# Attention's transposes moved from TensorE to DMA, a third early output group, and a reordered front

### What does this kernel compute?

```python
x = x + layernorm(attn(layernorm(x), Wq, Wk, Wv, Wo))
x = x + layernorm(ffn(layernorm(x), base_W, router_W, lora_A, lora_B))

# attn: x (2, 4096, 4096) f32; 32 query heads of 128, one key head and one value head (128)
Q = (x @ Wq.T).reshape(B, S, 32, 128).transpose(0, 2, 1, 3); K = x @ Wk.T; V = x @ Wv.T
Qr = Q * cos + rotate_half(Q) * sin; Kr = K * cos + rotate_half(K) * sin
# windows of 512 keys, one every 256: a = sigmoid(Qr_w @ Kr_w.T / sqrt(128)); w = (a / a.sum(-1)) @ V_w
# where two windows overlap: out = (1 - alpha) * older + alpha * newer, alpha = linspace(0, 1, 256)
return out.transpose(0, 2, 1, 3).reshape(B, S, 4096) @ Wo.T

# ffn: base layer, and the best 2 of 8 low-rank experts (rank 16)
rw = top2 of softmax(x @ router_W.T), normalised
return x @ base_W.T + 2 * sum_e rw_e * (x @ lora_A[e]) @ lora_B[e]
```

### What does the change do?

The transposes of the attention become DMA transposes on SyncE's queue, two for each step, which write `attn_T` themselves; the copies of ScalarE go with them. The PSUM bank that they used takes a third early output group, and the last four steps hold 22 matmuls of early groups each, for 15. In the front the weights of keys, values and the first two heads are loaded in f32 on SyncE's queue between the x tiles and cast by GpSimd; keys and values share a bank and run apart from each other; the first query units run tile by tile, as the table `FRONT` has it, and their rotary step on VectorE follows `FRONT_ROPE`. A small activation ahead of the first sigmoid uses its function once.

```diff
+FRONT = {0: [("k", 0)], 1: [("k", 1), ("v", 0), ("v", 1)], 2: [("k", 2), ("v", 2), (0, (0, 1, 2))],
+         3: [(0, (3,)), (1, None)], 4: [(4, (0,)), (5, (0,))], 5: [(2, None), (4, (1,)), (5, (1,))],
+         6: [(3, None), (4, (2,)), (5, (2,))], 7: [(4, (3,)), (5, (3,))], 8: [(6, None)], 9: [(7, None)]}
+
+FRONT_ROPE = {5: (0, 1), 7: (2,), 8: (3,), 9: (4, 5), 10: (6,), 11: (7,)}
...
-GAPS_END = [3, 3, 2, 2, 1, 1, 2, 1]
+GAPS_END = [4, 4, 2, 3, 2, 2, 3, 2]
...
-BK = [6, 7, 0, 1, 2, 3, 4, 5]
+BK = [6, 7, 5, 0, 1, 2, 3, 4]
...
+    wst = [sb(f"wst{i}", (128, D), F32, (R2 + 49152, W0 + 16384)[i]) for i in range(2)]
...
+    def q_bank(u):
+        return ps[(6, 7, 6, 7, 4, 5, 4, 5)[u]] if u < 2 * NQF else ps[6 + (u & 1)]
...
+        def w_stage(n):
+            if n >= 2:
+                e.wait_ge(s_wc, n - 1)
+            src = (wk_p[:, :], wv_p[:, :], wq_p[0:128, :], wq_p[128:256, :])[n]
+            e.dma_start(out=wst[n & 1][:, :], in_=src).then_inc(s_wst[n & 1], 16)
+
         x_tile(0)
+        w_stage(0)
         x_tile(1)
+        w_stage(1)
         e.dma_start(out=coso_s[:, :], in_=cos_o[:, :]).then_inc(s_rope, 16)
         e.dma_start(out=sino_s[:, :], in_=sin_o[:, :]).then_inc(s_rope, 16)
         x_tile(2)
-        e.dma_start(out=cosh_s[:, :], in_=cos_h[:, :]).then_inc(s_rope, 16)
-        e.dma_start(out=sinh_s[:, :], in_=sin_h[:, :]).then_inc(s_rope, 16)
+        w_stage(2)
+        x_tile(3)
+        w_stage(3)
+        for k in range(4, 7):
+            x_tile(k)
+        e.dma_start(out=cosh_s[:, :], in_=cos_h[:, :]).then_inc(s_ropeh, 16)
+        e.dma_start(out=sinh_s[:, :], in_=sin_h[:, :]).then_inc(s_ropeh, 16)
...
-        for k in range(3, NTX):
+        for k in range(7, NTX):
             x_tile(k)
+
+        for i in range(NSTEP):
+            hp, c = i // 4, i % 4
+            e.wait_ge(s_bl, 4 * (i + 1))
+            for h in range(2):
+                e.dma_start_transpose(
+                    out=attn_T[:, 2 * hp + h, 256 * c:256 * c + 256].rearrange("p (a b) -> p a b", a=2),
+                    in_=bl[i & 1][:, h, :, :].rearrange("p a b -> p (a b)")).then_inc(s_tr[i & 1], 16)
...
-        e.wait_ge(s_x[0][1], x_at(0))
-        e.dma_start(out=wk_s.rearrange("p a b -> p (a b)"), in_=wk_p[:, :]).then_inc(s_wkv, 16)
-        e.dma_start(out=wv_s.rearrange("p a b -> p (a b)"), in_=wv_p[:, :]).then_inc(s_wkv, 16)
-        for h in range(NQF):
-            e.wait_ge(s_x[h & 1][1], x_at(h + 2))
-            head(h)
+        for n in range(4):
+            dst = (wk_s, wv_s, wq_s[0], wq_s[1])[n]
+            e.wait_ge(s_wst[n & 1], 16 * (n // 2 + 1))
+            e.tensor_copy(dst.rearrange("p a b -> p (a b)"), wst[n & 1][:, :]).then_inc(s_wc)
+        e.wait_ge(s_wc, 4)
+        head(2)
+        head(3)
+        e.wait_ge(s_x[1][0], x_at(NTX - 1))
+        e.wait_ge(s_x[1][1], x_at(NTX - 1))
         for h in range(4, H):
             e.wait_ge(s_q, last_unit(h - 4) + 1)
             head(h)
-            if 6 <= h < 30 and h % 3 == 0:
-                x_copy(h // 3 - 2)
+            if h >= 9 and h % 3 == 0:
+                x_copy(h // 3 - 3)
...
+        def keys(k):
+
             e.wait_ge(s_t1e, 4 * (k + 1))
-            if k == 0:
-                e.wait_ge(s_wkv, 32)
+            e.wait_ge(s_wc, 1)
             if k >= 2:
-                e.wait_ge(s_kfree, k - 1)
                 e.wait_ge(s_ve, k - 1)
             for d in range(32):
-                e.matmul(kb[:, 0:128], wk_s[:, d, :], ln_of(d, k), start=(d == 0), stop=(d == 31))
-                m = e.matmul(vb[:, 0:128], ln_of(d, k), wv_s[:, d, :], start=(d == 0), stop=(d == 31))
+                e.matmul(ps[2 + (k & 1)][:, 0:128], wk_s[:, d, :], ln_of(d, k), start=(d == 0), stop=(d == 31))
+                yield
+
+        def values(k):
+            e.wait_ge(s_wc, 2)
+            for d in range(32):
+                m = e.matmul(ps[2 + (k & 1)][:, 128:256], ln_of(d, k), wv_s[:, d, :],
+                             start=(d == 0), stop=(d == 31))
...
+        def q_tiles(u, tiles):
+
+            h, f = UNITS[u]
+            if tiles[0] == 0:
+                if f == 0:
+                    e.wait_ge(s_wc, 3 + h)
+            for t in tiles:
+                k = 4 * f + t
+                e.wait_ge(s_t1e, 4 * (k + 1))
+                for d in range(32):
+                    m = e.matmul(q_bank(u)[:, 128 * t:128 * t + 128], wq_s[h % 4][:, d, :], ln_of(d, k),
+                                 start=(d == 0), stop=(d == 31))
+            if t == 3:
+                m.then_inc(s_q)
...
         for k in range(NTX + 1):
-            g = kv(k - 1) if k >= 1 else iter(())
+            g = keys_values(k - 1) if k >= 4 else iter(())
...
-            if k >= 4:
-                fill(front, 32)
+            for u, tiles in FRONT.get(k, ()):
+                if u == "k":
+                    fill(keys(tiles), 33)
+                elif u == "v":
+                    fill(values(tiles), 33)
+                elif tiles is None:
+                    fill(q_units(UNITS[u:u + 1]), 33)
+                else:
+                    q_tiles(u, tiles)
...
-        def at_transposes(i):
-            e.wait_ge(s_bl, 4 * (i + 1))
-            if i >= 1:
-                e.wait_ge(s_ate, i)
-            for h in range(2):
-                for qh in range(2):
-                    n = 2 * h + qh
-                    m = e.transpose(psb[5][:, n * 128:(n + 1) * 128], bl[i & 1][:, h, qh, :], identB[:, :])
-            m.then_inc(s_at)
...
-        def o_first_two():
+        def o_first_three():
             for d0, d1 in ((0, 16), (16, D_EARLY)):
-                yield from o_early(0, d0, d1)
-                yield from o_early(1, d0, d1)
+                for t in range(3):
+                    yield from o_early(t, d0, d1)
...
-            if i >= 1:
-                at_transposes(i - 1)
...
-        fill(rest, 2 * D_EARLY)
-
-
-        fill(o_early(2), D_EARLY)
-        at_transposes(NSTEP - 1)
+        fill(rest, 3 * D_EARLY + 1)
+
+
         fill(o_early(3), D_EARLY)
-        e.wait_ge(s_ate, NSTEP)
+        for p in range(2):
+            e.wait_ge(s_tr[p], 16 * NSTEP)
...
-            if 5 <= k:
-                if uf < 2 * NQF:
-                    q_rope(uf)
-                    uf += 1
-        while uf < 2 * NQF:
-            q_rope(uf)
-            uf += 1
+            for u in FRONT_ROPE.get(k, ()):
+                q_rope(u)
...
             if h == 0 and i >= 2:
-                e.wait_ge(s_at, i - 1)
+                e.wait_ge(s_tr[i & 1], 32 * (i // 2))
...
-        for k in range(NTX + 1):
+        for k in range(NTX + 2):
...
+            if k >= 2:
+
+                e.wait_ge(s_kfree, k - 1)
+                e.activation(out=v1[:, XO[k - 2], 1:129], in_=ps[2 + (k & 1)][:, 128:256],
+                             func=AF.Copy).then_inc(s_ve)
...
-        def at_evict(i):
-            hp, c = i // 4, i % 4
-            e.wait_ge(s_at, i + 1)
-            e.activation(out=attn_T[:, 2 * hp:2 * hp + 2, 256 * c:256 * c + 256],
-                         in_=psb[5][:, 0:512].rearrange("p (h q) -> p h q", h=2),
-                         func=AF.Copy).then_inc(s_ate)
...
+        e.activation(out=lnv[0][:, :], in_=eps_s[:, :], func=AF.Sigmoid)
```

More of the change, by code:

```diff
@@ L192, in build_program @@
     s_rope = sem("s_rope")
+    s_ropeh = sem("s_ropeh")
     s_one = sem("s_one")
     s_x = [[sem(f"s_x{b}{p}") for p in range(2)] for b in range(2)]
-    s_wkv = sem("s_wkv")
+    s_wst = [sem("s_wst0"), sem("s_wst1")]
+    s_wc = sem("s_wc")
     s_w = [sem(f"s_w{i}") for i in range(6)]
@@ L225, in build_program @@
     s_bl = sem("s_bl")
-    s_at = sem("s_at")
-    s_ate = sem("s_ate")
+    s_tr = [sem("s_tr0"), sem("s_tr1")]
     s_pmm = sem("s_pmm")
@@ L263, in w_head @@
     def w_head(h):
-        return 16 * (h // 4 + 1)
+        return 16 * (h // 4 + (h % 4 >= 2))
+    def q_bank(u):
+        return ps[(6, 7, 6, 7, 4, 5, 4, 5)[u]] if u < 2 * NQF else ps[6 + (u & 1)]
     def w_piece(p):
-        return 16 * ((8 if p % 6 < 4 else 0) + p // 6 + 1)
+        return 16 * ((7, 7, 8, 8, 0, 0)[p % 6] + p // 6 + 1)
     def last_unit(h):
@@ L305, in sync_body @@
         e.wait_ge(s_xb, 16 * NT)
-        e.wait_ge(s_at, NSTEP)
+        for p in range(2):
+            e.wait_ge(s_tr[p], 16 * NSTEP)
         residual(0)
@@ L398, in q_units @@
                 u = UNIT_AT[(h, f)]
-                bank = ps[6 + (u & 1)]
-                if u >= 2:
-                    e.wait_ge(s_qf, u - 1)
+                bank = q_bank(u)
+                if u in (2, 3) or u >= 6:
+                    e.wait_ge(s_qf, u - 5 if u in (8, 9) else u - 1)
                 if f == 0:
-                    e.wait_ge(s_w[h % 4], w_head(h))
-                if u in (0, NQF):
+                    e.wait_ge(s_wc, 3 + h) if h < 2 else e.wait_ge(s_w[h % 4], w_head(h))
+                if u < 2 * NQF:
                     e.wait_ge(s_t1e, 16 * (f + 1))
@@ L430, in t1_fill @@
             m.then_inc(s_t1)
```

(68 more changed lines are left out.)

### Where does the old version spend its time?

One profiled execution on the slowest core, in us unless ns is written; L12 is line 12 of the kernel. 1 busy time (PEld: TensorE's weight loads), 2 busy tenths in 40 slices (PEclk: granted clock), 3 DMA queues, 4 the chain that ended last, 5 costly groups with the idle time before them and its releaser, 6 DMA issues.

```text
span 1727.6 us, 27476 instructions; the slowest of 8 cores (1720.6 to 1727.6 us)
## 1 busy us (share of the span) xinstructions
PE 1642.7 (95%) x10320; PEld 880.1 (51%) x10320; DVE 734.2 (42%) x1879; ACT 565.8 (33%) x828; POOL 61.5 (4%) x120
## 2 busy tenths in 40 slices
PE   3699999999999999989999999999899999999996
PEld 2576455555555555544444444444564444444764
DVE  3687577677677767762011100117620100111155
ACT  3555444444444444451011100116640100110155
POOL 0000000000000000000000000000000000000000
PEclk9899999999999999999999999999999999999998
DMA  9957343544444422226844444446926444443468
GB/s 247 248 189 164 45 75 64 83 75 67 75 81 67 81 50 50 50 50 130 146 74 73 76 80 80 82 73 202 204 84 119 83 74 76 77 76 74 77 223 312
DMA packets 28448, 183.80 MB, mean 106 GB/s; under 512 B 3616, under 2 KB 4640, under 8 KB 9248
## 3 DMA queue, kind: packets, MB, share of 16 engines
q0 software_dynamic: 15936, 113.35, 38.7%
q1 hardware_dynamic: 12384, 68.71, 11.8%
HBM read 270.23 MB, written 33.55 MB: 176 GB/s over the span
## 4 chain that ended last, share of the span: by engine, by line
PE 88%; DMA 5%; DVE 4%; issue 1%; ACT 1%; DVEq 0%; SPq 0%; ACTq 0%; POOLq 0%
PE ps_all L407 25%; PE ps_all L509 23%; PE ps_all L628 19%; PE ps_all L487 5%; PE ps_all L471 5%; DMA xst<-x_ext 3%; PE ps_all L690 3%; DMA wp<-base_p 2%; PE ps_all L673 2%; PE ps_all L699 2%; PE ps_all L441 1%; PE ps_all L442 1%; PE ps_all L428 1%; DVE y L853 1%; PE ps_all L499 1%
## 5 line engine op out<-in xcount | busy, mean ns | idle before, releaser
L407 PE MATMUL ps_all<-ln1T,wq 128*128 128x512 bf16 x2048 | 522.4, 379 | 1.4 <-DVE rt L739 1.4
L509 PE MATMUL ps_all<-wp,attn_T 128*128 128x512 bf16 x2048 | 450.1, 380 | 1.0 <-DVE rt L739 1.0
L959 ACT ACTIVATE sig<-ps_all,kbias_s 128x512 bf16<-128x512 f32 x384 | 256.0, 686 | 277.5 <-PE ps_all L471 274.5
L628 PE MATMUL ps_all<-wp,ln2T 128*128 128x512 bf16 x1536 | 342.5, 380 | 4.2 <-DMA wp<-base_p 3.4
L509 PEld LDWEIGHTS ps_all<-wp,attn_T 128*128 128x128 bf16 x2048 | 199.5, 98 | 237.4 <-issue 2.0
L407 PEld LDWEIGHTS ps_all<-ln1T,wq 128*128 128x128 bf16 x2048 | 193.0, 98 | 201.4 <-issue 4.4
L628 PEld LDWEIGHTS ps_all<-wp,ln2T 128*128 128x128 bf16 x1536 | 149.6, 98 | 182.5 <-issue 5.9
L880 DVE BATCH_NORM_STATS2 bnz<-zt 128x6 f32<-128x512 bf16 (+1 forms) x56 | 36.3, 655 | 298.5 <-ACT zt L1028 298.5
L988 ACT ACTIVATE y<-ps_all 128x512 bf16<-128x512 f32 x64 | 37.9, 597 | 343.4 <-PE ps_all L509 343.4
L813 DVE BATCH_NORM_STATS2 bny_a<-y 128x6 f32<-128x512 bf16 x32 | 21.9, 692 | 291.8 <-ACT y L988 291.7
L471 PE MATMUL ps_all<-q,kT 128*128 128x512 bf16 x384 | 135.5, 380 | 4.1 <-ACT sig L959 2.4
(11 more groups left out here) (104 smaller groups left out, 1198.2 us busy)
## 6 DMA issues: line engine op xcount, KB each, us to landing
wq<-wq_p POOLq DMA_DIRECT2D x32, 1024.0 KB, 10.6
wp<-wo_p POOLq DMA_DIRECT2D x32, 1024.0 KB, 9.5
wp<-base_p POOLq DMA_DIRECT2D x32, 1024.0 KB, 8.4
xst<-x_ext SPq DMA_DIRECT2D x24, 1024.0 KB, 12.6
out<-ost SPq DMA_DIRECT2D x32, 512.0 KB, 3.0
xb_scratch<-x_ext POOLq DMA_DIRECT2D x8, 1024.0 KB, 18.7
xre<-xb_scratch SPq DMA_DIRECT2D x8, 1024.0 KB, 6.8
x_scratch<-y SPq DMA_DIRECT2D x8, 1024.0 KB, 10.3
```

Source lines behind the costliest of these rows:

```text
L407: m = e.matmul(bank[:, :], wq_s[h % 4][:, d, :], ln1T[:, d, 512 * f:512 * (f + 1)], start=(d == 0), stop=(d == 31))
L509: m = e.matmul(ps[BK[t]][:, :], attn_T[:, d, t * 128:(t + 1) * 128], wp_s[p % 6][:, d % 8, :], start=(d == 0), stop=(d == 31))
L628: m = e.matmul(b_bank(s, t)[:, :], ln2T[:, d, t * 128:(t + 1) * 128], wp_s[p % 6][:, d % 8, :], start=(d == 0), stop=False)
L959: e.activation(out=sig[i & 1][:, j, :], in_=ps[n % 3], func=AF.Sigmoid, scale=SCALE, bias=kbias_s[:, c * 6 + j:c * 6 + j + 1]).then_inc(s_sig)
```

### What were the times without the change?

| | before |
|---|---|
| time, median of 3 runs | 1730.68 us |
| the profiled execution's own time | 1729.31 us |
| its span, slowest core | 1727.6 us |
| PE busy | 1642.7 us (95%) |
| VectorE, ScalarE busy | 734.2 us (42%), 565.8 us (33%) |
| DMA queues of GpSimd (q0) and SyncE (q1), share of 16 engines | 38.7%, 11.8% |

### Did it help?

Run time went up by 2.9%.

| | before | after |
|---|---|---|
| time, median | 1730.66 us | 1779.29 us |
| ratio to before, 95% interval | | 1.0289 [1.0224, 1.0353] |
| the profiled execution's own time | 1729.31 us | 1774.49 us |
| its spans, all cores | 1720.6 to 1727.6 us | 1726.5 to 1772.9 us |
| first scores start, mean of 8 cores | 178.2 us | 184.5 us |

The change made the kernel slower by 2.2 to 3.5%. The last three rows are worked out from the first and last start of three lines on each core. The front ends 6 us later, the attention is 25 us longer in the mean and 45 us on the slowest core, core 4 (601.6 us before), and the output projection gives 4 us back. The cores, 7 us apart before, are now 46 us apart.

A forecast was written before the change was run, and what follows sets the result against it. The prediction took TensorE to bound the kernel where the change acts, except at the start, where full DMA engines set the pace. Gains of 11 + 14 + 4 = 29 us off 1730.7 gave 1702 us, range 1686 to 1720.

The forecast's parts named there:

- the other terms: Forecast gains besides the DMA transposes' price: front 11 us, TensorE's transposes in the attention 14 us, third early group 4 us.
- the 29 of the sum: Total forecast gain over front and attention: 11 + 14 + 4 = 29 us of 1730.7.
- The step that failed: Attention: 128 DMA transposes, two a step, were to cost nothing within a step of some 9.4 us.
- The way to the other side: Attention: DMA transposes of 6 us set a 12 us step, 166 us longer, about 1870 us; slower by over 2%: 0.06.
- Attention, 14 us for TensorE's transposes: Attention: 256 transposes leave TensorE, at 0.056 us each, all on the path, gaining 14 us.
- The third early group, 4 us: Attention's last steps: a third early group fills most of 5.8 us idle before the weighted sums, gaining 4 us.
- Front, 11 us from query work in the early hole: Front: query units 0 and 1 fill about 28 us of TensorE idle between 20 and 80 us, gaining 11 us.

### Why was the prediction wrong?

The kernel took 1779 us where 1702 were forecast, because the attention's DMA transposes get stuck behind other transfers of the same core. That is the main cause, 57.6 of the 77 us, and it is shown by one move. With the eight f32-to-bf16 copies of x issued in the output projection, not beside the attention's weight loads, the changed kernel took 1721.7 us, 57.6 us less than 1779.3. The same move in the kernel before changed nothing (ratio 0.9995), and the DMA transposes alone, put into the kernel before, took 1776.9 us. The rest is in the other terms: with the copies moved the change was worth 9 us, not the 29 of the sum.

**The step that failed** is the price of the DMA transposes, put at nothing: as the buffer is wanted only in the step after next, a step of some 9.4 us was said to let two of them "take up to that long for nothing". The allowance fits: with landings of up to 10.2 us nothing waited. The typical transpose fits into it (median 3.6 us to landing), but not every one does. They were priced as if the DMA engines did nothing else, though the attention has weight loads all along and eight copies. Where a copy is issued right beside two heads' weights, a transpose landed up to 26.9 us after its issue. The buffer of the blend has two places, so VectorE then stood still, 48.4 us in all on the slowest core, in seven places. TensorE waited for VectorE at the weighted sums and the query units, 48.0 us, against 5.8 us with the copies moved; its mean granted clock was 0.92 from 180 to 400 us and 0.96 from 400 to 600 us, against 0.98 and 1.00 with the copies moved, and the same matmuls took 12 us longer.

**The way to the other side** was seen in the right place, and as the wrong thing: transposes slow enough to set the pace of every step, 166 us. They are quick, and a few of them come late. The forecast had no term for lateness, and so gave slower by over 2% a chance of 0.06. The trace before gave the question, not the answer: from 400 to 600 us its DMA engines were 0.47 busy while TensorE was busy 199.10 of 200 us, as nothing in the attention waited for a DMA.

**What holds them up** is how much GpSimd's queue has under way beside them. With each copy moved some 19 us behind the weights of its pair of heads, still in the attention, the kernel took 1736 us, and the slowest core's wait fell to 17.0 us, its longest landing to 17.8 us. With the copies out of the attention, and only weight loads beside the transposes, the longest landing on the slowest core was 10.2 us and nothing waited; with the front's rotary steps one step earlier as well it was 12.8 us, with 4.7 us of waiting. On the eight cores of the changed kernel 126 of the 1,024 transposes took over 10 us to land: 125 of them beside a copy and a head's weights, one beside weights alone, none beside a copy alone.

With each copy cut in two, so that it has 240 packets more and smaller ones, the kernel took 1782 us: the size of the copies' packets is not it. The Trainium skill, "DMA: Bandwidth & Descriptors", section "Issuing engines are not separate DMA queues", says that transfers of all issuing engines run on the same 16 DMA engines and mix there; the trace agrees, with the seven late transposes of the chain landing 12 to 27 us after their issue behind GpSimd's transfers. The packet records show how: the two queues' packets start about one for one (16 and 16 in 5 us beside a copy of 32 KB packets), and a transpose has 256 of them. A late one lands about when the transfers beside it are through: six of the seven landed within 0.8 us of the copy or the load beside them. That taking turns is the whole reason is not shown (single packets of a load took up to 13.3 us, for 0.62 us in the median), and whether a transpose of fewer packets would land sooner was not tried.

**Attention, 14 us for TensorE's transposes: right, by this reckoning.** With the copies moved, the attention took 593.1 us in the mean of the cores, for 601.3 before. It holds 28 more early matmuls of some 0.216 us, 6.0 us: so 14.1 us came off.

**The third early group, 4 us: wrong, nearly nothing.** VectorE kept the weighted sums waiting 5.3 us on every core before and 3.5 to 6.9 us with the copies moved, in waits of 1.5 us at the longest, so little was filled. The work only moved: 6.0 us more in the attention, 4.5 us less behind it (442.9 us for 447.4). No run has the third group alone; what is measured is both terms together, 12.6 us where 18 were forecast.

**Front, 11 us from query work in the early hole: right up to 80 us, then given back, and more.** From 20 to 80 us TensorE on core 4 was busy 45.0 us, 34.4 before: 10.6 us gained. Then it ran into VectorE. In before it was busy for all of 80 to 170 us. Now VectorE waits 22.0 us for TensorE's values (before, 3.2 us for values and 13.9 us for queries), 14.4 us of it ahead of normalising a tile, since the keys' rotary step stands before that in its order; and TensorE waits for VectorE: 7.15 us at 133 us for the bank of an early query unit, and 3.65 us at 167 us for a tile, where no query work was left to run meanwhile. The first scores start 6 us later than before (184.5 us for 178.2; over all runs 178.2 to 179.8 us with the old front and 183.7 to 184.5 us with this one). With the rotary steps one step earlier the 7 us were gone, but the scores started only 2.1 us sooner. So the bank is one of several waits between the two engines; which order of VectorE's work would keep the gain was not tried.

### What carries over to other kernels?

A transfer that the compute engines wait for must be priced at its latest landing beside the loads of its own core, not at its median alone; look up what else is issued in that stage, and move what has no deadline there out of it. A copy that has cost nothing for as long as nobody waited for a DMA can become the bottleneck when someone does. Work put into an early hole is a gain only if the engine that runs beside it can keep ahead afterwards: compare the stage's end, not the hole.

### What did the runs show that was not expected?

The same program, with the same transfers, spreads from 1726.5 to 1772.9 us over the eight cores, nearly in the order of the wait for late transposes (13.2 to 48.6 us); before they were 7 us apart. And a transpose's time to landing has a long tail: 2.3 us at the least, 3.6 us in the median, 26.9 us at the most, in one stage of one core.
